# Order of row 0's and row 1's work ahead of an attention loop, and a low-rank product taken in two steps, in a two-layer kernel on eight cores

## The chip, the cores and the metric

One Trainium2 chip, eight cores, each running the same program on its own two of the sixteen batch rows. Nothing is exchanged between cores. The metric is the device time of the slowest core in microseconds (us), from single executions.

## The reference, cut to what matters

`x` is (16, 256, 128): 16 rows of 256 tokens with 128 features. It passes four sublayers, each of the form x = x + gate * f(layernorm(x) * (1 + c) + s), where s, c and gate come from a condition per row:

1. a gated scan over the 256 tokens and a 128x128 output product,
2. a choice layer: logits through rank 64 for 8 groups of 64 columns, the first largest of each group picks which of 512 hidden features are kept, relu, an output product,
3. causal attention with 16 heads of 64 and rotary positions,
4. a feed-forward layer whose two weights are both products of rank 32:

```python
P = jnp.einsum('bsd,dr->bsr', x, U1)                       # U1 128 x 32
H = jax.nn.gelu(jnp.einsum('bsr,rf->bsf', P, V1) + b1)     # V1 32 x 512
Q = jnp.einsum('bsf,fr->bsr', H, U2)
return jnp.einsum('bsr,rd->bsd', Q, V2) + b2
```

## The kernel before, in words

It is written by hand, engine by engine: TensorE, VectorE (DVE), ScalarE (ACT), GpSimd (POOL) and SyncE (SP) each have their own list of instructions in the order of the code, and semaphores between them. There is no scheduler: what stands first in the code of an engine goes first, and whatever waits holds all that stands behind it. Line numbers are those of the kernel before.

A core has two rows (0 and 1) of two token tiles of 128. Activations stand token-major in `x` (128 tokens x 128 features per tile) and, after `to_d_major` (two transposes, L866) and `modulate` (scale and shift, L331 on VectorE or L736 on ScalarE), feature-major in `hT` (128 features x 256 tokens). `normalise` (L323) gives `xn`. PSUM has eight banks of 128x512 in fp32, named by number all through the code, and each is used for many things one after the other.

Ahead of the attention loop (about 20 to 50 us) the choice layer of row 0, that of row 1 and the first attention work of row 0 are laid into one another (TensorE's list: L987 to L1015 and L1130 to L1155):

- `find_hidden(r, half)` (L920): half of the hidden features of row r, two products of 256 columns.
- `turn_hits(r, j, b)` (L926): four bf16 transposes of the hits of token tile j into bank b. VectorE finds the hits (`find_top`, `find_hits`), ScalarE copies them out (`hits_out`).
- `find_first(r, banks)` (L933): four bf16 products that leave the first of equal hits; ScalarE copies them out (`first_out`, into `picked`), VectorE joins them with the hidden features (`pick_hidden`, into `hid`).
- `feed_out(r, half)` (L942): the output product of the layer; then VectorE's `apply_gate` and `add_step`.
- `gate_products` (L852): gates of the later sublayers. `low_rank(b, which)` (L951): the product U1 V1 (`which` 0, a single product of 32 rows and 512 columns into bank 5, copied to `uv1` by ScalarE, L756) and U2 V2 (`which` 1, into bank 4, copied to `uv2`, L762). GpSimd multiplies `uv2` by row gates (`gate_down`).
- `project(u)` (L1042): queries and keys of unit u (two heads); there are 16 units, 8 for each row. `rotate_swap`, `rotate_cos` and `add_turned` on VectorE and `times_sine` and `add_turned` on GpSimd turn them by position.
- `first_v(j)` (L1140): the first 512 value columns of token tile j, into `FIRST_V_BANKS[j]`; ScalarE copies them (`first_v_out`).
- `scores(u)` (L1055), VectorE's `row_max`, ScalarE's `exps`, `turn(u)` (L1070: six transposes of the probabilities and two of the spread inverse row sums `inv_wide`), ScalarE's `turned_to_sbuf`, `weigh(u)` (L1087), VectorE's `scale_heads`, `project_out(u)` (L1113).

The loop (L1156) does for unit u: `turn(u)`, `project(u + 4)`, `scores(u + 2)`, `weigh(u)`, a slot with values of later heads, `project_out(u - 1)`. Heads 2u and 2u + 1 of a unit stand in different halves of the partitions, so their products in `scores` use 64 rows each.

The tail (L1168 to L1180). The last sublayer multiplies `hT` by `uv1` = U1 V1, made ahead, so that `up(r)` (L1017) is four products of 128 rows and 256 columns into banks 0 to 3; ScalarE takes the gelu of each as it lands (`gelus`, L828); `down(r)` (L1024) multiplies by `uv2_gated`, eight products; VectorE adds the result to `x` (`add_gated`, L564), and SyncE stores 128 KB for each row (L292). The last unit of row 1's attention is followed by its normalisation: `add_gated(ATTEND)`, statistics, `find_rstd` on GpSimd, `normalise`, two transposes, `modulate`.

`keep_warm(b, n)` (L861) issues n bf16 products of 512 columns on constant data into bank b, used by nothing.

## Time and profile before

| | us |
|---|---|
| median of three executions | 125.79 |
| lowest and highest | 125.51, 128.32 |
| the profiled execution: time | 125.64 |
| its slowest core (4): span from first to last instruction | 123.8 |
| spans of the eight cores | 121.7 to 123.8 |

The profile shows the slowest core. Its times count from that core's first instruction; the difference between 125.64 and 123.8 lies outside of that span. An fp32 product is recorded as two MATMUL records, a bf16 product or a transpose as one. The record of a product includes the pipe behind it, so records overlap: rows that merge several give start of the first to end of the last. PEld rows are weight loads. Line numbers are those of the kernel before; a buffer's trailing numbers are left out (`uv1` is `uv`, `w1` and `w2` are `w`, `u1T` stays).

### The profile page before, as it was taken

To read this page: it belongs to the slowest core of one execution; us is meant where nothing else is said; L and a number is where in the kernel's file an instruction comes from. 1 tells how busy PE (TensorE), PEld (TensorE's weight loads), DVE (VectorE), ACT (ScalarE), POOL (GpSimd) and SP (SyncE) were. 2 spreads that over 40 slices of the span, in tenths; PEclk is the share of its full clock that TensorE was granted. 3 is DMA by queue.
4 is the path that set the end of the run, shared out by engine and by line. 5 is a ranking of instruction groups with operands and counts; after the bars stand their busy time and mean duration, and the time that the engine had idled before them with its cause. 6 is when DMAs were issued, how large, how long until landed. Compare 5 with 4: busy or idle time off the path is not lost.

```text
span 123.8 us, 2508 instructions; the slowest of 8 cores (121.7 to 123.8 us)
## 1 busy us (share of the span) xinstructions
PE 113.9 (92%) x761; PEld 83.6 (68%) x762; DVE 86.9 (70%) x348; ACT 70.3 (57%) x219; POOL 63.8 (52%) x68
## 2 busy tenths in 40 slices
PE   5998989998999699899999999999999998989891
PEld 1454666764685396676786787687678666678890
DVE  6544878656699969896778669869768796744411
ACT  3224180564135726956955865775695594995350
POOL 4234170352446983788497866498489572000400
DMA  3598999200000000000000000000000000000011
GB/s 77 95 236 151 279 351 330 105 5 0 0 0 0 3 0 5 0 0 5 0 0 5 0 0 0 5 0 3 3 0 0 5 0 0 0 0 8 0 42 42
DMA packets 3741, 5.44 MB, mean 44 GB/s; under 512 B 1134, under 2 KB 2671, under 8 KB 3728
## 3 DMA queue, kind: packets, MB, share of 16 engines
q1 hardware_dynamic: 3086, 5.02, 13.0%
q10 hardware_dynamic: 578, 0.13, 1.7%
q0 software_dynamic: 64, 0.13, 0.5%
q8 instruction: 6, 0.10, 0.3%
q14 instruction: 7, 0.06, 0.1%
HBM read 5.02 MB, written 0.26 MB: 43 GB/s over the span
## 4 chain that ended last, share of the span: by engine, by line
PE 73%; DVE 10%; ACT 5%; DMA 5%; issue 3%; SPq 1%; POOL 1%; DVEq 0%; ACTq 0%
PE bank L1051 10%; PE bank L1099 9%; PE bank L1067 9%; PE bank L1079 7%; PE bank L1037 6%; PE bank L1125 6%; DMA x<-in_x_dram 5%; PE bank L946 3%; PE bank L922 3%; PE bank L1084 3%; PE bank L1029 2%; PE bank L869 2%; PE bank L907 2%; PE bank L917 2%; ACT turned L776 1%
## 5 line engine op out<-in xcount | busy, mean ns | idle before, releaser
L641 POOL TENSOR_TENSOR rope_b<-rope_s,rope_tab 128x512 f32<-128x512 f32 x16 | 20.4, 1273 | 16.5 <-DVE rope_s L460 14.4
L650 POOL TENSOR_TENSOR qk<-rope_a,rope_b 128x512 f32<-128x512 f32 x15 | 19.1, 1276 | 1.2
L588 POOL TENSOR_TENSOR rstd<-var_eps,minus_half 128x2 f32<-128x2 f32 x8 | 5.9, 742 | 25.6 <-DVE var_eps L320 25.5
L776 ACT ACTIVATE turned<-bank 128x512 f32<-128x512 f32 x32 | 17.4, 595 | 2.2 <-PE bank L1084 2.0
L1051 PE MATMUL bank<-hT,w_attn 128*128 128x256 f32 x64 | 16.5, 381 | 0.0
L1067 PE MATMUL bank<-qk 64*128 64x128 f32 (+1 forms) x128 | 14.8, 350 | 1.2 <-ACT val L802 1.2
L785 ACT ACTIVATE probs<-bank,nmax 128x256 f32<-128x256 f32 x32 | 15.4, 481 | 0.0
L481 DVE CUSTOM_DVE_ANT_0 bank<-bank,causal 128x256 f32<-128x256 f32 x32 | 14.9, 466 | 0.0
L1099 PE MATMUL bank<-turned,val 128*64 128x256 f32 (+1 forms) x128 | 13.9, 338 | 0.8 <-ACT turned L776 0.8
L783 ACT ACTIVATE probs<-bank,nmax 128x128 f32<-128x128 f32 x32 | 11.8, 368 | 3.1 <-DVE nmax L481 3.1
L1099 PEld LDWEIGHTS bank<-turned,val 128*64 128x64 f32 x128 | 8.0, 136 | 8.1 <-issue 5.9
L1079 PE MATMUL bank<-ident,probs 128*128 128x128 f32 x96 | 13.1, 273 | 0.0
L1067 PEld LDWEIGHTS bank<-qk 64*128 64x128 f32 x128 | 8.4, 186 | 6.7 <-issue 3.8
L797 ACT ACTIVATE val<-bank 128x256 f32<-128x256 f32 x12 | 4.6, 382 | 14.5 <-PE bank L1037 14.5
L1051 PEld LDWEIGHTS bank<-hT,w_attn 128*128 128x128 f32 x64 | 11.1, 190 | 1.5 <-issue 0.5
L460 DVE STREAM_SHUFFLE rope_s<-bank 128x512 f32<-128x512 f32 x16 | 11.7, 729 | 0.0
L1079 PEld LDWEIGHTS bank<-ident,probs 128*128 128x128 f32 x96 | 11.0, 141 | 0.1
L479 DVE CUSTOM_DVE_ANT_0 bank<-bank,causal 128x128 f32<-128x128 f32 x32 | 9.5, 297 | 2.1 <-PE bank L1067 1.9
L463 DVE TENSOR_TENSOR rope_a<-bank,rope_tab 128x512 f32<-128x512 f32 x16 | 10.8, 674 | 0.0
L1037 PE MATMUL bank<-w_attn,hT 128*128 128x256 f32 (+1 forms) x28 | 10.5, 458 | 0.0
L508 DVE TENSOR_TENSOR oT<-bank,turned 128x256 f32<-128x256 f32 x16 | 6.7, 420 | 2.4 <-PE bank L1099 2.4
L460 DVE LOAD_MASK_SELECT rope_s<-bank x16 | 0.2, 14 | 11.4 <-PE bank L1051 11.2
(119 smaller groups left out, 223.5 us busy)
## 6 DMA issues: line engine op xcount, KB each, us to landing
w_attn<-in_w_attn_dram SPq DMA_DIRECT2D x3, 512.0 KB, 6.8
wmod<-in_wmod_dram SPq DMA_DIRECT2D x4, 192.0 KB, 7.1
w<-in_w_dram SPq DMA_DIRECT2D x2, 256.0 KB, 7.7
rope_tab<-in_rope_dram SPq DMA_DIRECT2D x1, 512.0 KB, 8.0
woT<-in_woT_dram SPq DMA_DIRECT2D x1, 512.0 KB, 9.2
x<-in_x_dram SPq DMA_DIRECT2D x2, 128.0 KB, 4.3
out_dram<-x SPq DMA_DIRECT2D x2, 128.0 KB, 1.7
m_bias<-in_m_bias_dram SPq DMA_DIRECT2D x1, 130.0 KB
```

What stands on the lines that cost most here:

```text
L460: dve.stream_shuffle(rope_s[:, u % 2, :], project_bank(u)[:, :], SWAP).then_inc(swapped, 1)
L481: dve.tensor_tensor_reduce(s[:, P:3 * P], s[:, P:3 * P], causal[:, :], -1.0, FAR, ALU.add, ALU.min, nmax[:, h % 4, 1:2]).then_inc(nmax_don ...
L641: pool.tensor_tensor(rope_b[:, u % 2, :], rope_s[:, u % 2, :], rope_tab[:, 2:4, :].rearrange("p a t -> p (a t)"), ALU.mult)\
L650: pool.tensor_tensor(qk[:, u % QK_DEPTH, :], rope_a[:, u % 2, :], rope_b[:, u % 2, :], ALU.add)\
L776: act.activation(turned[:, h % 4, :], turn_bank(u, side)[:, :], ACT.Copy).then_inc(turned_out, 1)
L783: act.activation(probs[:, h % 4, 0:P], s[:, 0:P], ACT.Exp, bias=nmax[:, h % 4, 0:1], scale=-1.0, accum_out=rsum[:, h % 4, 0:1])
L785: act.activation(probs[:, h % 4, P:3 * P], s[:, P:3 * P], ACT.Exp, bias=nmax[:, h % 4, 1:2], scale=-1.0, accum_out=rsum[:, h % 4, 1:2]).th ...
L1037: return pe.matmul(psum, hT[:, r, tok], w_attn[:, 2, cols], start=True, stop=True)
L1051: last = pe.matmul(project_bank(u)[:, i * T:(i + 1) * T], w_attn[:, i, cols], hT[:, r, :], start=True, stop=True)
L1067: last = pe.matmul(score_bank(h)[:, at], pair[:, queries], pair[:, keys], start=True, stop=True)
L1079: pe.transpose(turn_bank(u, side)[:, cols], probs[:, h % 4, cols], ident[:, :])
L1099: last = pe.matmul(weigh_bank(u)[side, kt * P:T], val[:, t, kt, head * DH:(head + 1) * DH], turned[:, h % 4, 2 * kt * P:(2 + kt) * P], sta ...
```

## The change

Row 0's pieces ahead of the loop. On TensorE `turn_hits(0, 0)` and `turn_hits(0, 1)` stand each ahead of a `find_hidden(0, ...)` instead of behind it; `find_first(0)` ahead of the gate products; `find_hidden(1, 0)` behind `project(0)` and `turn_hits(1, 0)`; `first_v(1)` ahead of `scores(0)`, in bank 4 instead of 3; `feed_out(1)` behind `turn(0)` inside the loop. VectorE does `find_hits(1, 1)` ahead of `rotate_swap(0)`. ScalarE copies both first value tiles ahead of the first exps.

On TensorE, ahead of the loop, the code of before has (w1 `find_hidden`, ident_bf `turn_hits`, hT,w_attn `project`, w_attn,hT `first_v`, qk `scores`, w2,hid `feed_out`, ident `turn(0)`):

```order
L937 MATMUL bank4<-hitsT,first_bf 128x256 x2
L1037 MATMUL bank6<-w_attn,hT 128x512
L1067 MATMUL bank2<-qk 128x128
L1067 MATMUL bank1<-qk 128x128
L1067 MATMUL bank2<-qk 128x256
L1067 MATMUL bank1<-qk 128x256
L1037 MATMUL bank3<-w_attn,hT 128x512
L1051 MATMUL bank0<-hT,w_attn 128x256 x2
L1067 MATMUL bank3<-qk 128x128
L1067 MATMUL bank2<-qk 128x128
L1067 MATMUL bank3<-qk 128x256
L1067 MATMUL bank2<-qk 128x256
L946 MATMUL bank7<-w2,hid 128x128 x8
```

and the code of after, at the same place:

```order
L952 MATMUL bank4<-hitsT,first_bf 128x256 x2
L1055 MATMUL bank6<-w_attn,hT 128x512
L1055 MATMUL bank4<-w_attn,hT 128x512
L1085 MATMUL bank2<-qk 128x128
L1085 MATMUL bank1<-qk 128x128
L1085 MATMUL bank2<-qk 128x256
L1085 MATMUL bank1<-qk 128x256
L1069 MATMUL bank0<-hT,w_attn 128x256 x2
L1085 MATMUL bank3<-qk 128x128
L1085 MATMUL bank2<-qk 128x128
L1085 MATMUL bank3<-qk 128x256
L1085 MATMUL bank2<-qk 128x256
```

The second value product moved from behind the first scores to ahead of them and into the bank that `find_first` fills; the eight products of `feed_out(1)` moved behind the transposes of unit 0, which follow next.

The last unit. The transposes of `inv_wide` stand ahead of `project_out(13)`, and VectorE copies the last head's turned block (`last_turned`) where ScalarE copied both.

The last sublayer. `uv1` is no longer made. The weights come as `u1`, 128x128, U1 repeated four times along the columns, and `v1`, 128x128, whose partitions 32c to 32c + 31 hold V1's columns for quarter c. `reduce_up(r)` is one product, `hT` by `u1`, 256 columns into bank 4: four copies of the rank-32 result, one under the other. ScalarE (row 0) or VectorE (row 1) copies it to `hu`. `up(r)` is then four products of 32 rows each, quarter c from partitions 32c on, into bank c. ScalarE waits for all four before the first gelu. `down(0)` is no longer parted by row 1's transposes: those stand behind it and behind two fillers, and further fillers stand behind `reduce_up(0)`, `reduce_up(1)` and `up(1)`. Row 1's result goes into two banks, one for each token tile; VectorE adds them one by one; SyncE stores the first tile, ScalarE the last.

TensorE's tail before (uv1 `up`, uv2_gated `down`, ident `to_d_major` of row 1):

```order
L1125 MATMUL bank7<-woT_gated,oT 128x128 x4
L1021 MATMUL bank0<-hT,uv1 128x256
L1021 MATMUL bank1<-hT,uv1 128x256
L1021 MATMUL bank2<-hT,uv1 128x256
L1021 MATMUL bank3<-hT,uv1 128x256
L1029 MATMUL bank6<-uv2_gated,hid 128x128 x4
L869 MATMUL bank4<-ident,xn 128x128 x2
L1029 MATMUL bank6<-uv2_gated,hid 128x128 x4
L1021 MATMUL bank0<-hT,uv1 128x256
```

and after (u1 `reduce_up`, v1 `up`):

```order
L1143 MATMUL bank7<-woT_gated,oT 128x128 x4
L1029 MATMUL bank4<-hT,u1 128x256
L879 MATMUL bank3<-filler 128x512 x2
L1039 MATMUL bank0<-hu,v1 128x256
L1039 MATMUL bank1<-hu,v1 128x256
L1039 MATMUL bank2<-hu,v1 128x256
L1039 MATMUL bank3<-hu,v1 128x256
L1047 MATMUL bank6<-uv2_gated,hid 128x128 x8
L879 MATMUL bank5<-filler 128x512 x2
L884 MATMUL bank4<-ident,xn 128x128 x2
L1029 MATMUL bank4<-hT,u1 128x256
L879 MATMUL bank3<-filler 128x512 x2
```

Row 1's transposes moved from the middle of row 0's second product to behind it and two fillers, and each first product became a reducing one and four small ones.

VectorE's tail is, before:

```order
L335 TENSOR_SCALAR hT<-bank4,modT 128x256
L571 TENSOR_TENSOR x<-x,bank6 128x256
L571 TENSOR_TENSOR x<-x,bank5 128x256
```

and after:

```order
L338 TENSOR_SCALAR hT<-bank4,modT 128x256
L576 TENSOR_TENSOR x<-x,bank6 128x256
L585 COPY hu<-bank4 128x256
L590 TENSOR_TENSOR x<-x,bank5 128x128
L590 TENSOR_TENSOR x<-x,bank7 128x128
```

The copy of the reduced product is new between row 1's `hT` and its result, and the last addition is parted.

The diff, cut to its core:

```diff
 FAR = 3e38
-FIRST_V_BANKS = (6, 3)
+FIRST_V_BANKS = (6, 4)
 FEED_Y = (1, 7)
...
 SCAN_Y = (4, 3)
-DOWN_Y = (6, 5)
+DOWN_Y = ((6, 6), (5, 7))
+HU_BANKS = (4, 4)
 AHEAD = 4
...
             sp.dma_start(full(w2), a["w2"]).then_inc(s_w2, 16)
-            for dst, name in ((u1T, "u1T"), (v1, "v1"), (u2T, "u2T"), (v2, "v2"), (b1, "b1")):
+            for dst, name in ((u1, "u1"), (v1, "v1"), (u2T, "u2T"), (v2, "v2"), (b1, "b1")):
                 sp.dma_start(full(dst), a[name]).then_inc(s_rank_w, 16)
...
             sp.dma_start(full(woT), a["woT"]).then_inc(s_woT, 16)
-            for r in range(ROWS):
-                sp.wait_ge(each["x"][r], nth("x", GELU))
-                sp.dma_start(out[:, r * NT:(r + 1) * NT, :], row_tiles(r)).then_inc(s_out, 16)
-            sp.wait_ge(s_out, 16 * ROWS)
+            sp.wait_ge(each["x"][0], nth("x", GELU))
+            sp.dma_start(out[:, 0:NT, :], row_tiles(0)).then_inc(s_out, 16)
+            sp.wait_ge(each["x"][last_row], nth("x", GELU))
+            sp.dma_start(out[:, TILES - NT:TILES - 1, :], x[:, TILES - NT:TILES - 1, :]).then_inc(s_out, 16)
+            sp.wait_ge(s_out, 16 * (ROWS + 1))
...
             dve.wait_ge(s_attn_c, 32)
+            find_hits(1, 1)
             rotate_swap(0)
-            find_hits(1, 1)
             rotate_cos(0)
...
                     modulate(GELU, 0, bank[0][:, 0:T])
+            dve.wait_ge(turned_ps, 2 * UNITS)
+            dve.tensor_copy(turned[:, (2 * UNITS - 1) % 4, :], turn_bank(UNITS - 1, 1)[:, :]).then_inc(last_turned, 1)
             scale_heads(UNITS - 2)
...
             modulate(GELU, last_row, bank[4][:, 0:T])
-            for r in range(ROWS):
-                add_gated(GELU, r, bank[DOWN_Y[r]][:, 0:T])
+            add_gated(GELU, 0, bank[DOWN_Y[0][0]][:, 0:T])
+            dve.wait_ge(L[GELU]["hu_ps"][last_row], 1)
+            dve.tensor_copy(hu[:, last_row, :], bank[HU_BANKS[last_row]][:, 0:T]).then_inc(L[GELU]["hu"][last_row], 1)
+            dve.wait_ge(each["biased"][last_row], nth("biased", GELU))
+            for j in range(NT):
+                i = last_row * NT + j
+                dve.wait_ge(each["y"][last_row], nth("y", GELU) + j)
+                dve.tensor_tensor(x[:, i, :], x[:, i, :], bank[DOWN_Y[last_row][j]][:, j * P:(j + 1) * P], ALU.add)\
+                   .then_inc(each["x"][last_row], 1)
...
             copy_gates(GELU, 4, T)
-            act.wait_ge(uv_ps, 1)
-            act.activation(uv1[:, :], bank[5][:, :], ACT.Copy).then_inc(uv_copied, 1)
             act.wait_ge(each["xT"][1], nth("xT", CHOOSE))
...
             act.activation(hm[0:RANK_MASK, :], bank[5][0:RANK_MASK, 0:T], ACT.Copy).then_inc(L[CHOOSE]["hm"][1], 1)
-            act.wait_ge(uv_ps, 2)
+            act.wait_ge(uv_ps, 1)
             act.activation(uv2[:, :, :].rearrange("p c d -> p (c d)"), bank[4][:, :], ACT.Copy).then_inc(uv_copied, 1)
...
             first_v_out(0)
+            first_v_out(1)
             for h in range(2):
                 exps(h)
-            first_v_out(1)
             for u in range(UNITS):
...
                 turned_to_sbuf(u, 0)
-                turned_to_sbuf(u, 1)
+                if u < UNITS - 1:
+                    turned_to_sbuf(u, 1)
                 if u < UNITS - 2:
...
             def gelus(r):
+                act.wait_ge(L[GELU]["up"][r], FC)
                 for c in range(FC):
-                    act.wait_ge(L[GELU]["up"][r], c + 1)
                     act.activation(hid[:, r, c, :], up_place(c), ACT.Gelu_apprx_tanh, bias=b1[:, c:c + 1]).then_inc(L[GELU]["act"][r], 1)
...
             act.activation(unused[:, :], ident[:, 0:1], ACT.Gelu_apprx_tanh)
+            act.wait_ge(L[GELU]["hu_ps"][0], 1)
+            act.activation(hu[:, 0, :], bank[HU_BANKS[0]][:, 0:T], ACT.Copy).then_inc(L[GELU]["hu"][0], 1)
             act.wait_ge(s_rank_w, 80)
...
                 gelus(r)
+            act.wait_ge(each["x"][last_row], nth("x", GELU) + 1)
+            act.dma_start(out[:, TILES - 1, :], x[:, TILES - 1, :]).then_inc(s_out, 16)
...
             pe.wait_ge(narrow, 1)
+            turn_hits(0, 0, 0)
             pe.wait_ge(s_choose_w, 48)
...
             find_hidden(0, 0)
-            turn_hits(0, 0, 0)
+            turn_hits(0, 1, 5)
             pe.wait_ge(gate_copied, 4)
             find_hidden(0, 1)
-            turn_hits(0, 1, 5)
+            pe.wait_ge(narrow, 2)
+            find_first(0, (1, 2))
             gate_products(ATTEND, 4, 0)
             gate_products(GELU, 4, T)
-            pe.wait_ge(narrow, 2)
-            find_first(0, (1, 2))
-            pe.wait_ge(s_rank_w, 80)
-            low_rank(5, 0)
             pe.wait_ge(L[CHOOSE]["picked"][0], 1)
...
             pe.wait_ge(gate_copied, 8)
-            low_rank(4, 1)
-            pe.wait_ge(uv_copied, 1)
+            pe.wait_ge(s_rank_w, 80)
+            low_rank_out(4)
             reduce_h()
...
             to_d_major(ATTEND, 0, halves(bank[6]))
-            pe.wait_ge(uv_copied, 2)
+            pe.wait_ge(uv_copied, 1)
             find_logits_1(1)
-            find_hidden(1, 0)
+            def reduce_up(r):
+                pe.wait_ge(each["h"][r], nth("h", GELU))
+                pe.matmul(bank[HU_BANKS[r]][:, 0:T], u1[:, :], hT[:, r, :], start=True, stop=True)\
+                  .then_inc(L[GELU]["hu_ps"][r], 1)
...
-                pe.wait_ge(each["h"][r], nth("h", GELU))
+                pe.wait_ge(L[GELU]["hu"][r], 1)
+                if r > 0:
+                    pe.wait_ge(L[GELU]["act"][r - 1], FC)
                 for c in range(FC):
-                    pe.matmul(up_place(c), uv1[:, c * P:(c + 1) * P], hT[:, r, :], start=True, stop=True)\
-                      .then_inc(L[GELU]["up"][r], 1)
+                    rows = slice(c * RANK, (c + 1) * RANK)
+                    last = pe.matmul(up_place(c), v1[rows, :], hu[rows, r, :], start=True, stop=True)
+                last.then_inc(L[GELU]["up"][r], FC)
...
                     for j in range(NT):
-                        last = pe.matmul(bank[DOWN_Y[r]][:, j * P:(j + 1) * P], hid[:, r, c, j * P:(j + 1) * P],
-                                         uv2_gated[:, r, c, :], start=(c == 0 and j == 0), stop=(c == FC - 1),
-                                         skip_group_check=True)
-                if c == FC - 1:
-                    last.then_inc(each["y"][r], 1)
+                        last = pe.matmul(bank[DOWN_Y[r][j]][:, j * P:(j + 1) * P], hid[:, r, c, j * P:(j + 1) * P],
+                                         uv2_gated[:, r, c, :], start=(c == 0 and (j == 0 or r == last_row)),
+                                         stop=(c == FC - 1), skip_group_check=True)
+                        if c == FC - 1 and (j == NT - 1 or r == last_row):
+                            last.then_inc(each["y"][r], 1)
...
             turn_hits(1, 0, 1)
+            find_hidden(1, 0)
             find_hidden(1, 1)
...
             first_v(0)
-            scores(0)
             pe.wait_ge(L[CHOOSE]["picked"][1], 2)
             first_v(1)
+            scores(0)
             project(3)
+            scores(1)
             pe.wait_ge(L[ATTEND]["v"][0], 2)
-            scores(1)
-            pe.wait_ge(L[CHOOSE]["hid"][1], 2)
-            for half in range(2):
-                feed_out(1, half)
+            pe.wait_ge(L[CHOOSE]["hid"][1], 1)
             for u in range(UNITS - 2):
                 turn(u)
+                if u == 0:
+                    pe.wait_ge(L[CHOOSE]["hid"][1], 2)
+                    for half in range(2):
+                        feed_out(1, half)
                 if u + AHEAD < UNITS:
...
             turn(UNITS - 1)
+            project_out(UNITS - 3)
             weigh(UNITS - 2)
...
             project_out(UNITS - 1)
+            reduce_up(0)
+            keep_warm(3, 2)
             up(0)
-            down(0, range(0, 2))
+            down(0)
+            keep_warm(5, 2)
             to_d_major(GELU, 1, halves(bank[4]))
-            down(0, range(2, FC))
+            reduce_up(1)
+            pe.wait_ge(L[GELU]["act"][0], FC)
+            keep_warm(3, 2)
             up(1)
+            keep_warm(5, 2)
             down(1)
...
         "woT": i["L1_attn_wo"].T.reshape(PAIRS, P, D).transpose(1, 0, 2),
-        "u1T": i["L1_ffn_U1"].T,
-        "v1": i["L1_ffn_V1"],
+        "u1": np.tile(i["L1_ffn_U1"], (1, FC)),
+        "v1": i["L1_ffn_V1"].reshape(RANK, FC, P).transpose(1, 0, 2).reshape(FC * RANK, P),
         "u2T": i["L1_ffn_U2"].T,
```

Left out here: the buffers and semaphores that go with it, `low_rank` without its first case, and `weigh(15)`'s wait for the VectorE copy.

## Rows read from the trace of the kernel before

**Rows 1.** Cores: span of the slowest core and its mean granted TensorE clock.

```profile
core 4: 123.8 us, clock 1.000
```

**Rows 2.** Page, part 1: busy us, share of the span, instructions.

```profile
PE 113.9 (92%) x761; PEld 83.6 (68%) x762; DVE 86.9 (70%) x348; ACT 70.3 (57%) x219; POOL 63.8 (52%) x68
```

**Rows 3.** Windows, core 4, 56 to 100 us: columns in its first line.

```profile
core 4: us, PE busy (x) PEld busy (x) DVE busy (x) ACT busy (x) POOL busy (x), PEclk, DMA share, GB/s
56.00:100.00 44.00, 44.00 (x339) 33.26 (x338) 34.20 (x153) 30.41 (x110) 32.09 (x27) 1.00 0.01 2
```

**Rows 4.** Chain of waits, two units of the loop: start us, us, what.

```profile
63.65 0.65 PE bank L1079 x6
...
68.11 0.66 PE bank L1079 x6
```

**Rows 5.** Timeline, 20 to 52 us: start us, us, engine, line, operation, [idle before, releaser].

```profile
21.07 0.69 DVE L380 TENSOR_TENSOR hits<-bank,top 128x512 bf16<-128x512 f32 x1
...
23.73 0.60 PE L937 MATMUL bank<-hitsT,first_bf 128*128 128x256 bf16 x4
...
24.26 1.12 PE L953 MATMUL bank<-v,u1T 32*128 32x512 f32 x2
...
25.69 2.02 PE L946 MATMUL bank<-w,hid 128*128 128x128 f32 x16 [0.30 <-DVE hid L388]
...
33.18 1.03 PE L1051 MATMUL bank<-hT,w_attn 128*128 128x256 f32 x4
...
37.33 0.60 PE L937 MATMUL bank<-hitsT,first_bf 128*128 128x256 bf16 x4
...
37.75 1.09 ACT L733 ACTIVATE picked<-bank 128x512 bf16<-128x512 f32 x2 [0.69 <-PE bank L937]
...
38.72 0.93 PE L1067 MATMUL bank<-qk 64*128 64x128 f32 x8
...
40.92 1.29 DVE L388 SCALAR_TENSOR_TENSOR hid<-bank,picked 128x512 f32<-128x512 f32 x2
...
42.73 0.93 PE L1067 MATMUL bank<-qk 64*128 64x128 f32 x8 [1.16 <-ACT val L802]
...
43.58 2.05 PE L946 MATMUL bank<-w,hid 128*128 128x128 f32 x16
...
45.74 0.42 DVE L344 TENSOR_TENSOR step<-bank,gate 128x256 f32<-128x256 f32 x1 [1.01 <-PE bank L946]
...
50.93 0.44 PE L1084 MATMUL bank<-ident,inv_wide 128*128 128x128 f32 x2 [0.62 <-DVE inv_wide L492]
```

**Rows 6.** Timeline, 108 to 122 us, all engines.

```profile
108.91 0.44 DVE L492 STREAM_SHUFFLE inv_wide<-inv 128x256 f32<-128x256 f32 x1
...
109.27 0.61 PE L1125 MATMUL bank<-woT_gated,oT 128*128 128x128 f32 x4
...
110.03 0.87 PE L1099 MATMUL bank<-turned,val 128*64 128x256 f32 x8
...
111.25 0.87 PE L1099 MATMUL bank<-turned,val 128*64 128x256 f32 x8 [0.36 <-ACT turned L776]
...
113.19 1.89 PE L1021 MATMUL bank<-hT,uv 128*128 128x256 f32 x8
...
116.29 0.44 PE L869 MATMUL bank<-ident,xn 128*128 128x128 f32 x2 [0.32 <-DVE xn L327]
...
116.84 0.54 DVE L335 TENSOR_SCALAR hT<-bank,modT 128x256 f32<-128x256 f32 x1 [0.60 <-PE bank L869]
...
117.46 1.97 PE L1021 MATMUL bank<-hT,uv 128*128 128x256 f32 x8
...
118.11 3.94 SPq L294 DMA_DIRECT2D out_dram<-x  x2
...
118.17 1.77 ACT L831 ACTIVATE hid<-bank,b 128x256 f32<-128x256 f32 x4 [2.58 <-PE bank L1021]
...
121.25 0.42 DVE L571 TENSOR_TENSOR x<-x,bank 128x256 f32<-128x256 f32 x1 [3.17 <-PE bank L1029]
```

**Rows 7.** Page, part 5: ScalarE's copies of 128x256 out of PSUM, busy and mean ns.

```profile
L797 ACT ACTIVATE val<-bank 128x256 f32<-128x256 f32 x12 | 4.6, 382 | 14.5 <-PE bank L1037 14.5
```

28 lines of the change are left out of this document (13 added, 15 removed).

## The prediction

> **What bounds the kernel now.** First the cores and the page: core 4 is the slowest, and its TensorE is busy 92% of the span [rows 1, 2]. Then the windows: between 56 and 100 us it is busy without a gap [rows 3], and the chain of waits is there nothing but TensorE, one unit of two heads every 68.11 - 63.65 = 4.46 us [rows 4]. No instruction of a unit in that stretch is changed, so whatever the change does ahead of it counts only by how much earlier or later TensorE enters that stretch, and whatever it does behind it counts by the tail's own chain. I read the two ends in the timeline.
>
> The entry. TensorE's last long wait ahead of the stretch is at 50.93, for `inv_wide` of unit 1 [rows 5]. VectorE works without a gap from 45.74 (`apply_gate(CHOOSE, 1)`) to 50.88, and before 45.74 it had idled 1.01 for `feed_out(1)`, which began at 43.58. So the entry is set by the start of `feed_out(1)`, not by TensorE's backlog.
>
> The tail. Row 1's normalised tiles are transposed at 116.29, hT starts at 116.84 and takes 0.54, the first product starts at 117.46, the first gelu at 118.17, the second product ends just ahead of the last addition, which starts at 121.25 and takes 0.42, and the store is issued right behind it, at 121.70 (SyncE's row ends at 122.05 with that issue of 0.35) [rows 6]. The shape to see: gelus (four in 1.77) lie under the two products, TensorE is the chain.
>
> All sums are made against the profiled execution: its span 123.8 and the 1.8 around it are the 125.64 that it took, 0.15 under the median 125.79.
>
> **Front, step by step.** (1) `turn_hits(0, 1)` goes ahead of `find_hidden(0, 1)`. It needs the hits that VectorE ends at 21.07 + 0.69 = 21.76 [rows 5]; 0.10 for the semaphore, 0.22 of transposes, 0.25 to ScalarE, 0.60 for its copy and 0.14 back give `find_first(0)` at about 23.1 where it stood at 23.73. The two gate products (0.95) move behind it, under ScalarE's and VectorE's work. (2) `low_rank(5, 0)` at 24.26, a 32-row product, goes; it lay in TensorE's wait for `hid` (25.69), so its 0.86 are worth nothing, and its 0.66 copy on ScalarE was not last either. Gain so far 0.6, and it carries through row 1's choice and row 0's normalisation, all chained. (3) `find_hidden(1, 0)` (0.86) moves behind `project(0)`: that starts at 33.18 - 0.6 - 0.86, held to about 31.8 by hT: gain 1.4. (4) The 0.86 come back before `project(1)`; `find_first(1)` stands at about 36.6 instead of 37.33, gain 0.7, and ScalarE's two copies, which took 37.75 to 38.84, end near 38.12. (5) Here the gain turns. `first_v(1)` now stands ahead of `scores(0)` and writes bank 4, which `find_first(1)` filled: it waits for both copies. 38.12 + 0.14, then 0.86 + 0.10 after an idle spell, + 0.09 for the change to 64-row operands: `scores(0)` starts at S = 39.3, against 38.72. That 0.09 is today's gap: 37.33 + 0.44 + 0.86 = 38.63 against 38.72 [rows 5]. Loss 0.6.
>
> (6) From S the engines run as today: both `pick_hidden` end at 40.92 + 1.29 = 42.21, which is S + 3.5, and the inverse and its spread (0.22 and the 0.44 of 108.91 [rows 6]) end at S + 4.16. `scores(1)` (0.86) no longer waits 1.16 for ScalarE's `val` (42.73) and is done by then, and so are the six transposes of `turn(0)`, but for at most 0.1. The two of the inverse follow (0.22), to S + 4.54 = 43.85, and only then comes `feed_out(1)`, which stood at 43.58. VectorE's gate follows at 46.0 instead of 45.74 and its 5.1 us without a gap are unchanged. **Term A = +0.3** (43.85 - 43.58): turn(0) is 1.6 us earlier, which nobody waits for, and the part that somebody waits for is later. If `first_v(1)` were hidden altogether, S would be about 38.4 and A = -0.6; with a further 0.3 in (5), A = +0.6. Those are its bounds. The rank weights' loads grow by 96 KB, but land far ahead of the 27th us; cost nothing (if not, they show at `low_rank_out`, at most some tenths). `rotate_swap(0)` and `find_hits(1, 1)` change places: inside (5).
>
> **Loop exit.** `turn(15)`: the inverse is spread at 108.91 + 0.44 = 109.35, so its two transposes, now ahead of `project_out(13)` (109.27, 0.44), start at 109.4 and end by 109.7; with the product, `weigh(14)` starts at 110.2 instead of 110.03. VectorE now copies the last head (128x512 out of PSUM: 0.65 to 0.7 by half of the row at 40.92) beside ScalarE, both done near 110.6, so `weigh(15)` follows at 110.9 instead of 111.25. **Term B = -0.35**; bounds 0 (the copy late) and -0.5.
>
> **Tail.** (7) Row 1's transposes. Today they stand between the halves of `down(0)`, ready at 116.29; with B at 115.93. Now they stand behind all of `down(0)` and two fillers. `up(0)` starts at 113.19 today [rows 6], with B its place is 112.85: `reduce_up(0)` 0.43 and 0.16 to the end of the pipe; ScalarE's copy of 128x256, 0.38 [rows 7], ends at 113.82; `up(0)` starts at 113.95, its results are all there at 114.55 (two rounds of 0.22, the last one's pipe 0.38 in place of 0.22); four gelus (1.77) end at 116.35; the last quarter of `down(0)`, 0.14 + 0.45 + an idle spell's 0.1, ends near 117.05; two fillers of 0.22 (four bf16 products of 256 columns take 0.44 from 37.33) give 117.47. **Term C = +1.5** (117.47 - 115.93). Bounds: +1.1 without the fillers' cost, +1.8.
>
> (8) hT to first gelu. Today 118.17 - 117.38 = 0.79. Then: 0.08 + reduce 0.30 + pipe 0.38 + VectorE's copy 0.04 + 0.42 + 0.10, `up(1)` 0.26 + 0.38, 0.04: 2.0. **Term D = +1.2**.
>
> The value in D and C that no row shows is `up` as four products of 32 rows each in a row group of its own. The nearest rows: a single 32-row product of 512 columns costs as much as a full one (24.26), and two heads of 64 rows go side by side: `scores` moves 2 x (128 + 256) = 768 columns in 0.93, pipe included, at 38.72, where the projection's 512 columns at 33.18 take 1.03 by themselves, 0.86 and the pipe [rows 5]. I take four side by side, 0.43; upper bounds are two by two, 0.86, and one after the other, 1.73. Where a page speaks: the Trainium skill, "TensorE: Matmul & The Clock Gate", Measured speedup vs the span model, gives 3.07 for four row groups of 32 at 512 columns. By an estimate from that figure `up` would be 0.56, and the sum 0.3 higher. No row here shows it.
>
> (9) First gelu to last addition. Today 118.17 to 121.68: 3.5, products of 1.8 + 1.8 being the chain. Now the gelus are: 1.77, then 0.14, the last quarter of `down(1)` 0.43 + 0.28 of pipe, and the second of two half additions about 0.3: 2.95. **Term E = -0.55**. The fillers in front of `up(1)` and `down(1)` lie in waits of 0.7 and 0.5: nothing. If that cover were gone, 0.4 each.
>
> (10) The end. The last store is half as large and goes out on ScalarE's queue. Today 2.1 us from issue to the end of the span (121.70 to 123.8), mostly not bytes. **Term F = -0.1**, bounds 0 and -0.9.
>
> A second page bears on (7) and (8): the 0.09 ahead of 38.72 between a full and a 64-row product [rows 5] is what the Trainium skill, "TensorEngine Tiling (Array Packing)", Key Properties, calls a drain at each change of tiling mode. The tail gets four such changes on the chain; by the row they come to 0.36, which speaks against the change. I have counted half of it in the 0.10s above; with all of it the sum is 0.2 higher.
>
> **Sum.** 0.3 - 0.35 + 1.5 + 1.2 - 0.55 - 0.1 = +2.0. 125.64 + 2.0 = **127.6 us**, 1.6% slower. About 2% (2.5 us) is what a measurement of this kernel can tell from no change.
>
> **Rivals.**
> *Row groups run two by two* (slower). Place: `up(0)` and `up(1)`, both on the chain; price 0.43 each, in all +2.9, 128.5 us, 2.3%. It decides from about 0.25 more per `up`. For it: the trace shows side by side only for two. Against it: those two cost nothing extra. One after the other would be 2 x 1.3 more, 130.2 us.
> *The front's gain survives.* If `scores(0)` starts as early as find_first(1) does, with A = -0.7 to -1.0 rather than +0.3, and C near 1.1: 126.0 us. For it: 1.4 us are really gained at `project(0)`. Against it: step (5) puts 0.95 of product and a wait ahead of the one instruction that VectorE needs.
> *Clearly faster.* Needs A near -1.4 and row 1's transposes not late at all, so that the narrower product wins on TensorE what it saves, 1.3 per row: 125.64 - 1.4 - 0.35 + 1.2 - 0.55 - 0.1 = 124.4, and with `up` also shortening the wait for the transposes 123. For it: in program order TensorE's work does fall by 2 x 1.3 + 0.86 us. Against it: the tail's chain becomes ScalarE's gelus, and the first of them starts 1.4 after TensorE is free for row 0.
> *The clock drops in the tail.* The granted clock of this core is 1.000 over its whole span [rows 1], though TensorE idled 1.16 before 42.73, and the new waits are shorter. If it fell to 1.2 GHz from 117 on, about 1.6 us of product double: 129.2 us.
>
> **How the numbers follow.** Forecast as summed 0.52; two by two or one by one 0.15; clock or some other added wait in the tail 0.10; front's gain survives 0.17; clearly faster 0.06. The forecast's own range is 126.7 to 128.5, by the bounds of A (-0.6, +0.6), C (-0.4, +0.3) and F. For 8 in 10 I reach down to the surviving gain and up to two by two: 125.6 to 128.9. Slower by over 2% means over 128.15: the second and third cases and a tail of the first, 0.28. Faster by over 2% 0.04. Within 2% 0.68.
>
> **What would show it.** Right: `find_first(0)` about 0.6 earlier, `project(0)` 1.4 earlier, `scores(0)` 0.6 later, `feed_out(1)` 0.3 later; the wait for `inv_wide` of unit 1 longer than now by over 1 us; `up` in about 0.45 with four starts close together; row 1's transposes 1.1 us later on the clock of a trace shifted by A, behind the fillers; from hT to the first gelu 2.0; from the first gelu to the last addition under 3. Wrong: if unit 1's `inv_wide` comes earlier than 50.9, A is wrong; if the transposes wait for `xn` and not for TensorE's queue, C is; if `up` takes 0.9 or more, D.

## The result, and the profile after

The kernel before took 125.65 us (median of 4), the changed kernel 128.13 (median of 4, 127.61 to 128.66): ratio 1.021, 95% interval 1.015 to 1.027, slower. The forecast was 127.6, its own range 126.7 to 128.5, and the range for 8 in 10 was 125.6 to 128.9. Ratios here and below leave out executions in which one die of the chip was disturbed, so a median can lie off its ratio. The profiled execution took 127.61, against 125.64 for the profiled one of before.

Core 1 is now the slowest; its clock is whole:

```profile
core 1: 125.8 us, clock 1.000
```

Cores differ by when the input reaches them (`scan_out(1)`, the output product of row 1's first sublayer, from `woutT`, starts between 17.9 and 20.1 us in these two traces), so I read every time from the start of `scan_out(1)`: 20.11 us on core 4 of before, 19.91 on core 1 of after. From there the cores of a kernel agree within 0.06 us, unless a clock falls. "+13.07" below means so long after that start; rows of after are compared with rows of before by adding 0.2 to them.

The entry to the loop is read at TensorE's two transposes of unit 1's `inv_wide`: 50.93 in [rows 5], which is +30.82, and 51.00 in after, which is +31.10. The texts set ahead of e9 to e12 count another row under that name, VectorE's `inv_wide` for unit 2, which starts 3.37 us later in every kernel here (54.30 in before, +34.19) where no clock falls. So 3.37 is to be taken off their numbers.

The front of after, core 1, in the timeline (start us, us, engine, line, operation, [idle before, releaser]), to be read beside [rows 5]:

```profile
22.79 0.60 PE L952 MATMUL bank<-hitsT,first_bf 128*128 128x256 bf16 x4
...
24.74 2.02 PE L961 MATMUL bank<-w,hid 128*128 128x128 f32 x16 [0.46 <-DVE hid L391]
...
31.37 1.09 PE L1069 MATMUL bank<-hT,w_attn 128*128 128x256 f32 x4
...
36.30 0.60 PE L952 MATMUL bank<-hitsT,first_bf 128*128 128x256 bf16 x4
...
36.72 1.09 ACT L745 ACTIVATE picked<-bank 128x512 bf16<-128x512 f32 x2 [0.54 <-PE bank L952]
36.74 2.25 PE L1055 MATMUL bank<-w_attn,hT 128*128 128x512 f32 x4
...
38.91 0.93 PE L1085 MATMUL bank<-qk 64*128 64x128 f32 x8
...
41.72 0.93 PE L1085 MATMUL bank<-qk 64*128 64x128 f32 x8 [0.82 <-ACT probs L795]
...
43.29 0.38 PE L1100 MATMUL bank<-ident,inv_wide 128*128 128x128 f32 x2
43.51 1.95 PE L961 MATMUL bank<-w,hid 128*128 128x128 f32 x16
...
45.14 1.27 POOL L662 TENSOR_TENSOR qk<-rope_a,rope_b 128x512 f32<-128x512 f32 x1
...
45.56 0.42 DVE L347 TENSOR_TENSOR step<-bank,gate 128x256 f32<-128x256 f32 x1 [0.64 <-PE bank L961]
...
46.02 0.67 DVE L305 TENSOR_TENSOR x<-x,step 128x256 f32<-128x256 f32 x1
...
51.00 0.44 PE L1100 MATMUL bank<-ident,inv_wide 128*128 128x128 f32 x2 [1.74 <-DVE inv_wide L495]
```

To see: everything up to `find_first(1)` is early, row 0's first projection by 1.6 us (+13.07 before, +11.46 now), and at `scores(0)` the gain is gone (+18.61, +19.01). TensorE then runs ahead again and waits for unit 1's `inv_wide`, 1.74 us where it was 0.62. Its release comes 0.28 later than before (+31.10, +30.82), so the early work was worth nothing at the entry to the loop. The row that I had not foreseen is the addition at 46.02: 0.67 us for what takes 0.42.

The loop's exit and the tail, same core and columns, beside [rows 6]:

```profile
109.47 0.44 PE L1100 MATMUL bank<-ident,inv_wide 128*128 128x128 f32 x2
...
109.94 0.69 DVE L565 COPY turned<-bank 128x512 f32<-128x512 f32 x1 [0.53 <-PE bank L1100]
...
110.28 1.52 PE L1117 MATMUL bank<-turned,val 128*64 128x256 f32 x16
...
112.88 0.60 PE L1029 MATMUL bank<-hT,u 128*128 128x256 f32 x2
113.08 0.42 DVE L576 TENSOR_TENSOR x<-x,bank 128x256 f32<-128x256 f32 x1 [0.81 <-PE bank L1143]
...
113.51 0.38 ACT L846 ACTIVATE hu<-bank 128x256 f32<-128x256 f32 x1 [1.57 <-PE bank L1029]
...
113.95 0.71 PE L1039 MATMUL bank<-hu,v 32*128 32x256 f32 x8
...
114.79 1.57 ACT L842 ACTIVATE hid<-bank,b 128x256 f32<-128x256 f32 x4 [0.90 <-PE bank L1039]
115.32 0.60 DVE L330 TENSOR_SCALAR xn<-x,mean_var,rstd 128x128 f32<-128x128 f32 x2 [0.81 <-POOL rstd L600]
...
115.41 2.02 PE L1047 MATMUL bank<-uv_gated,hid 128*128 128x128 f32 x16 [0.74 <-ACT hid L842]
...
117.27 0.59 PE L879 MATMUL bank<-filler 128*128 128x512 bf16 x2
...
117.70 0.38 PE L884 MATMUL bank<-ident,xn 128*128 128x128 f32 x2
118.19 0.54 DVE L338 TENSOR_SCALAR hT<-bank,modT 128x256 f32<-128x256 f32 x1 [2.27 <-PE bank L884]
...
119.53 0.42 DVE L585 COPY hu<-bank 128x256 f32<-128x256 f32 x1 [0.47 <-PE bank L1029]
120.00 0.31 PEld L1039 LDWEIGHTS bank<-hu,v 32*128 32x128 f32 x8 [0.58 <-DVE hu L585]
...
120.79 1.56 ACT L842 ACTIVATE hid<-bank,b 128x256 f32<-128x256 f32 x4 [4.43 <-PE bank L1039]
...
121.41 2.02 PE L1047 MATMUL bank<-uv_gated,hid 128*128 128x128 f32 x16
123.31 0.49 DVE L590 TENSOR_TENSOR x<-x,bank 128x128 f32<-128x128 f32 x2 [3.36 <-PE bank L1047]
...
123.83 0.35 ACTq L851 DMA_DIRECT2D out_dram<-x  x1
```

To see: row 1's normalised tiles are ready at 115.92 (`xn`, 115.32 + 0.60), and their transposes start at 117.70; what holds them is TensorE's queue. Then a chain through three engines (TensorE, VectorE, TensorE, ScalarE) runs from hT to the first gelu: 118.73 to 120.79, 2.06 us, against 0.79 before. From row 1's attention addition to the start of the last addition it is 113.08 to 123.52 (the second half of the pair at 123.31), 10.44 us; before it was 7.86.

### The profile page after: what moved, and what is told of

It is laid out like the page before. It is cut to its first block, busy times and chain, and to the rows that moved or that the text cites. A ratio compares the mean times of both kernels' runs of the same rounds, so it can differ in the third digit from the quotient of the medians.

```text
span 125.8 us, 2533 instructions; the slowest of 8 cores (123.9 to 125.8 us)
## 1 busy us (share of the span) xinstructions
PE 112.0 (89%) x772; PEld 80.6 (64%) x772; DVE 88.7 (70%) x351; ACT 69.7 (55%) x218; POOL 64.0 (51%) x68
## 4 chain that ended last, share of the span: by engine, by line
PE 74%; DVE 9%; ACT 5%; DMA 5%; issue 3%; SPq 1%; DVEq 0%; ACTq 0%
PE bank L1069 10%; PE bank L1117 10%; PE bank L1085 9%; PE bank L1097 8%; PE bank L1055 6%; PE bank L1143 6%; DMA x<-in_x_dram 5%; PE bank L1100 3%; PE bank L1047 3%; PE bank L961 3%; PE bank L937 3%; PE bank L922 2%; PE bank L932 2%; PE bank L884 2%; PE bank L918 1%
## 5 line engine op out<-in xcount | busy, mean ns | idle before, releaser
L786 ACT ACTIVATE turned<-bank 128x512 f32<-128x512 f32 x31 | 16.9, 596 | 1.3 <-PE bank L1100 1.0
L879 PE MATMUL bank<-filler 128*128 128x512 bf16 x20 | 7.3, 480 | 1.4 <-DVE filler L407 1.4
```

The lines of the kernel that those rows point to most:

```text
L786: act.activation(turned[:, h % 4, :], turn_bank(u, side)[:, :], ACT.Copy).then_inc(turned_out, 1)
```

## The experiments

Twelve kernels ran, each beside the kernel before on the same chip.

**The two halves of the change.** e1 is before with the new order alone, e2 the changed kernel with the old order.

```
e1: turn_hits(0, 0) first, gates behind find_first(0), find_hidden(1, 0) behind project(0),
    first_v(1) ahead of scores(0) in bank 4, feed_out(1) behind turn(0); low_rank(5, 0) kept, old tail
e2: that order undone; all else as in the changed kernel
```

> The kernel before with the reordering ahead of the loop alone (the tail and U1 V1 as before). My theory (step 6): scores(0) later, feed_out(1) 0.3 later, unit 1's inverse 0.3 later, so +0.3 us against before (ratio 1.001 to 1.005), project(0) about 1.4 earlier all the same. Rival (the front's gain survives): -0.7 to -1.4 us. If the mean clock of some cores is below 0.99 here and TensorE's rows are twice as long somewhere behind 49 us, the longer idle time ahead of unit 1's inverse is what costs the further 0.5 us that the changed kernel's median shows over its profiled execution.

> The changed kernel with the order ahead of the loop as before: exit of the loop, two-step product, fillers and parted store alone. My theory (terms B to F): +1.7 to +2.0 us against before. Rival (the tail gains, the front loses): below before. If cores with a mean clock below 0.99 show here and not in e1, the lower clock belongs to the tail's waits.

e1: ratio 1.014 (1.003 to 1.026). e2: ratio 1.015 (1.006 to 1.024), as expected. In steps: e2 reaches unit 1's `inv_wide` at +30.82, just as before, though its front has no `low_rank(5, 0)`; row 1's attention addition is 0.38 earlier (+92.91 against +93.29) and the tail 10.44, as in after. e1 missed its expectation of 0.3 us: it reaches `inv_wide` at +31.65, which is 0.83 later than before and 0.55 later than after (+31.10). The only work of the front that stands between e1 and after is `low_rank(5, 0)` with its copy. In the old order this product is free; in the new one `hid` is there while it still runs, and its time is paid. `feed_out(0)` starts behind it at +5.36 (e1, core 0):

```profile
23.15 1.12 PE L953 MATMUL bank<-v,u1T 32*128 32x512 f32 x2
...
24.20 2.05 PE L946 MATMUL bank<-w,hid 128*128 128x128 f32 x16
```

In after, without the product, it waits for `hid` and starts at +4.83 (the row at 24.74), in before at +5.58. So the new order alone costs 0.83, and the low-rank product taken away gives 0.55 of it back. The clock tells the two apart as well: all four executions of e1 had a core with a mean clock below 0.99 and none of e2's four, which speaks against the tail as what lowers it.

**The tail: fillers, and the place of row 1's transposes.**

```
e3: all keep_warm(...) of the tail removed
e4: -  down(0); keep_warm(5, 2); to_d_major(GELU, 1, ...)
    +  down(0, range(0, 2)); to_d_major(GELU, 1, ...); down(0, range(2, FC))
```

> The changed kernel without its eight new fillers. My theory: only the pair ahead of row 1's transposes is on the chain, so -0.4 us against the changed kernel, +1.6 to +2.1 against before, all TensorE rows at the higher clock. Rival (the fillers hold the clock): TensorE's rows in the tail twice as long on some cores, and as slow as the changed kernel or slower.

> The changed kernel with row 1's two transposes back between the halves of down(0), and the pair of fillers ahead of them gone. My theory (term C, step 7): the transposes start at 116.3 instead of 117.7, hT 1.4 earlier and everything behind it too: -1.4 us against the changed kernel, +0.6 to +1.1 against before. Rival (the gelus or GpSimd's rstd hold row 1 anyway): -0.4 or less.

e3: ratio 1.023 (1.013 to 1.034), no gain, though its tail is shorter by 0.39 (10.05). Three of its eight cores, in four of five executions, ran at a reduced clock, in the trace at 52 to 53 us and not in the tail; more on this below. e4: ratio 1.012 (1.000 to 1.025), tail 9.11, 1.33 shorter than after where 1.4 was expected. In its timeline (core 4, tail; its clock had fallen at 51 us and was whole again):

```profile
115.58 1.13 PE L1047 MATMUL bank<-uv_gated,hid 128*128 128x128 f32 x8 [0.75 <-ACT hid L842]
116.54 0.38 PE L884 MATMUL bank<-ident,xn 128*128 128x128 f32 x2
116.76 1.06 PE L1047 MATMUL bank<-uv_gated,hid 128*128 128x128 f32 x8
...
117.65 0.68 PE L1029 MATMUL bank<-hT,u 128*128 128x256 f32 x2
...
119.63 1.57 ACT L842 ACTIVATE hid<-bank,b 128x256 f32<-128x256 f32 x4 [3.10 <-PE bank L1039]
```

To see: the transposes stand between the two halves of the product, and the second half of `down(0)` lies in the wait for hT. From the transposes to the first gelu it is 3.09 us here (116.54, 119.63) and 3.09 in after (117.70, 120.79). The tail lost 2.58 in all (10.44 against 7.86). So 1.33 of it, half, is the place of the transposes with the two fillers ahead of them (0.39 of it, by e3), and the other 1.25 is left for the step through rank 32 and what comes with it.

**The entry: which order would have kept the gain.**

```
e5: after, with keep_warm(7, 6) ahead of the wait for unit 1's inverse
e6: after, with scores(0) ahead of first_v(1), and exps(0), exps(1) ahead of the second copy
e7: e6, with feed_out(1) ahead of turn(0)
```

> The changed kernel with scores(0) ahead of first_v(1) (bank 4 stays) and ScalarE's second value copy behind the first exps, as before. Step (5) of my prediction: scores(0) about 1.2 us earlier than in the changed kernel, feed_out(1) about 0.7 earlier (turn(0) now waits for the second value copy), unit 1's inverse with it: -0.7 us against the changed kernel. Rival: the chain from scores(0) is not what sets the entry of the loop: no change.

> As the one before, and feed_out(1) ahead of turn(0) again. Step (6): feed_out(1) starts right behind scores(1), about 2 us earlier than in the changed kernel, VectorE's idle time ahead of its gate goes, and unit 1's inverse comes 1.5 to 2.0 us earlier: -1.7 us against the changed kernel or more (the clock no longer falls), about +0.2 us against before. Rival: another engine (GpSimd's rotation, ScalarE) sets the entry then: -0.7 us.

e6: ratio 1.007 (1.003 to 1.012). `scores(0)` comes at +17.79 instead of +19.01 and `inv_wide` at +29.98 instead of +31.10: 1.1 us come back, more than the 0.7 expected. This is step (5) shown: the value product, which waits for its bank, stood in the way of the scores (e6 keeps bank 4, so it is the order that counts). e7: 1.015 (1.004 to 1.027). `feed_out(1)` starts 1.3 us earlier than in e6 (+21.45 against +22.73), but `inv_wide` only 0.09 (+29.89): 1.2 earlier than in after, where 1.5 to 2.0 was expected, and the time missed its expectation by more than 1 us. Three of e7's four executions had a core below 0.99 and one of e6's ten, which fits e7's longer time. Where the entry's gain went, the traces say. First e6, then e7, core 0 of each:

```profile
42.77 1.27 POOL L662 TENSOR_TENSOR qk<-rope_a,rope_b 128x512 f32<-128x512 f32 x1
43.53 0.42 DVE L347 TENSOR_TENSOR step<-bank,gate 128x256 f32<-128x256 f32 x1 [0.98 <-PE bank L961]
43.99 0.43 DVE L305 TENSOR_TENSOR x<-x,step 128x256 f32<-128x256 f32 x1
```

```profile
42.60 0.42 DVE L347 TENSOR_TENSOR step<-bank,gate 128x256 f32<-128x256 f32 x1
42.96 1.26 POOL L662 TENSOR_TENSOR qk<-rope_a,rope_b 128x512 f32<-128x512 f32 x1
43.06 1.45 DVE L305 TENSOR_TENSOR x<-x,step 128x256 f32<-128x256 f32 x1
```

To see: in e6 the residual addition starts near the end of GpSimd's addition and takes 0.43. In e7 it starts 0.10 behind GpSimd's start and takes 1.45; it ends 0.29 after GpSimd's end (44.51 against 44.22). In after it is the same with less overlap: GpSimd to 46.41, the addition to 46.69, 0.28 behind it, 0.67 us long. In before the two do not overlap, and it takes 0.42 (core 4):

```profile
44.94 1.27 POOL L650 TENSOR_TENSOR qk<-rope_a,rope_b 128x512 f32<-128x512 f32 x1
46.20 0.42 DVE L302 TENSOR_TENSOR x<-x,step 128x256 f32<-128x256 f32 x1
```

The addition reads both of its operands from SBUF; the gate product beside it, which reads one from PSUM, is 0.42 long also where it lies wholly beside GpSimd's (45.56 in after). The Trainium skill, "SBUF — State Buffer", SBUF: two separate sides, says that such a VectorE operation and one of GpSimd that reads SBUF exclude each other for the whole instruction. The trace agrees with it (1.45 for 0.43), but for the end: the addition ends 0.28 to 0.29 behind GpSimd's, and not a whole 0.43. So VectorE's gain was held until GpSimd was through. No run moves GpSimd's addition alone; what speaks for this cause is that the same end comes out at three different starts (after, e7, e12 below).

**Front, exit and store without the new products.** e8 is before with the front of e7 (but `low_rank(5, 0)` kept), the exit and the halved last addition and store; e9 has only exit and store; e10 is e8 with six fillers in the wait for unit 1's inverse; e11 is e10 with `low_rank(5, 0)` behind `feed_out(0)`; e12 is e10 with that product in the place of four of the six fillers.

```
e8:   -  FIRST_V_BANKS = (6, 3)                  +  FIRST_V_BANKS = (6, 4)
      +  turn_hits, find_first(0), find_hidden(1, 0) and find_hits(1, 1) in the order of after
      +  wait for the value copies behind feed_out(1), not ahead of scores(1)
e8, e9: +  last head's copy on VectorE, project_out(UNITS - 3) behind turn(UNITS - 1)
        +  DOWN_Y = ((6, 6), (5, 7)), last addition and store in halves; up, down as before
e10:  +  if u == 1:
      +      pe.wait_ge(each["gated"][1], nth("gated", CHOOSE))
      +      keep_warm(7, 6)
         pe.wait_ge(inv_done, u + 1)
e11:  -  low_rank(5, 0)                # ahead of the wait for picked
      +  low_rank(5, 0)                # behind feed_out(0, 1)
e12:  -  low_rank(5, 0)                # in the front
      +  keep_warm(7, 2); low_rank(7, 0)   # in that wait; ScalarE copies it behind exps(5)
```

> The kernel before with that repaired front (turn_hits, find_first and project(0) early, first_v(1) in bank 4 behind scores(0), feed_out(1) ahead of turn(0)), the changed kernel's exit of the loop (term B, VectorE copies the last head) and its parted last addition and store, but U1 V1 as one matrix and the tail's order of before. Sum: -1.6 (front) - 0.35 (B) - 0.3 (store): 2.0 to 2.4 us faster than before, ratio 0.982. Rival: the front's gain is again given back at the loop's entry: -0.6 us.

> The kernel before with two parts of the change alone: the loop exit (last head's copy on VectorE, project_out(13) behind turn(15)) and the last addition and store in halves. Its front and its tail's products are those of before. Steps expected from the start of scan_out: feed_out(1) at +23.5 and inv_wide of unit 1 at +34.2, both as before; row 0's attention addition at +92.9 (0.38 earlier); last addition 7.9 behind it, as before; span's end 2.3 after the start of the last addition instead of 2.6. If my theory of the granted clock holds (it falls behind the new front's longer wait for unit 1's inverse) no core shows a fall near 52 us, and the median is 0.6 under before: ratio 0.995. Rival: the falls come with anything that makes the kernel denser; then cores with a granted clock under 0.99 are as many as with the front (one or more in most executions) and the ratio is 1.00.

> e8_front_exit_store with six filler products (512 columns, bank 7, about 1.3 us) ahead of the transposes of unit 1's inverse, where TensorE waits 1.9 us. Nothing else is changed. Steps expected as in e8: inv_wide of unit 1 at +33.8, attention addition at +92.5, last addition 7.9 behind. If the clock falls there because of that wait, no core shows a fall near 52 us and the median comes down to that of e8's undisturbed executions, 124.1 to 124.8, ratio 0.99. Rival: the falls come all the same (or the falls near 9 us and the late arrival of the input carry the median): ratio 0.997 as e8.

> e10_front_exit_fill with low_rank(5, 0) behind feed_out(0, 1) instead of ahead of the wait for picked. Prediction's step (2) held its 0.86 us for hidden; e1 against e6 say that in the new order it costs some 0.3 to 0.55 because find_first(0) now comes late enough that feed_out(0) queues behind it. If so, feed_out(0) starts as soon as hid is there, and unit 1's inv_wide comes at +33.3 to +33.5 (0.3 to 0.5 earlier than e10's). Rival: the 0.86 is only moved, ahead of row 1's transposes and reduce_h, which row 1's choice waits for: inv_wide at +33.8 or later.

> e10_front_exit_fill with low_rank(5, 0) taken out of the front altogether: it writes bank 7 in the wait ahead of unit 1's inverse, in place of four of the six fillers, and ScalarE copies its result behind exps(5), where it idles 1.3 us. Expected from the start of scan_out, by the difference that the same product made between e1 and e6: find_first(1) +16.4 (0.55 earlier than e10), scores(0) +17.8, feed_out(1) +21.45. VectorE's addition x + step of row 1 (426 ns alone) should start near +24.1 but not end before +25.58, that is 0.29 behind GpSimd's addition of qk, which runs from +24.03 to +25.29: it then takes 1.45 us as in e7, e8 and e10, and inv_wide of unit 1 comes at +33.26, only 0.54 earlier than in e10; attention addition +91.98, last addition 7.92 behind it. Ratio 0.988 to 0.989. Rival 1: the length of that addition has nothing to do with GpSimd; then it takes 0.43 and inv_wide comes near +32.2. Rival 2: ScalarE's copy (0.66) is late for unit 1 or 2 and TensorE stalls behind it; then inv_wide is as said but the attention addition comes later than +92.2.

| kernel | ratio, 95% | transposes of unit 1's `inv_wide` | attention addition, row 1 | from there to last addition |
|---|---|---|---|---|
| before | 1 | +30.82 | +93.29 | 7.86 |
| after | 1.021 (1.015 to 1.027) | +31.10 | +93.19 | 10.44 |
| e8 | 0.997 (0.992 to 1.002) | +30.43 | +92.52 | 7.92 |
| e9 | 0.993 (0.989 to 0.997) | +30.82 | +92.91 | 7.92 |
| e10 | 0.993 (0.988 to 0.997) | +30.43 | +92.52 | 7.92 |
| e11 | 1.004 (1.001 to 1.008) | +30.94 | +93.03 | 7.92 |
| e12 | 0.981 (0.973 to 0.990) | +29.89 | +91.98 | 7.92 |

e9 shows that exit and store are a gain by themselves: 0.38 at the exit, as B said, and 0.2 at the end. e8 was a miss, 0.997 for the 0.982 expected. Its front brings 0.39 at the entry where I had 1.6: `low_rank(5, 0)` is kept, which e12 below shows to cost 0.54, and VectorE's addition takes 1.45 beside GpSimd's as in e7. Those 0.39 should still have made it better than e9 and did not. In 7 of its 10 executions one to four cores had a mean clock below 0.99 (e9: in 1 of 12); the three without took 124.1 to 124.8, about 1.0 under such executions of before (125.6), which is what its steps add up to. e8's core 6 against its core 4, in windows (columns in the first line), from the wait on; core 6 starts `scan_out(1)` 0.3 us earlier:

```profile
core 6: us, PE busy (x) PEld busy (x) DVE busy (x) ACT busy (x) POOL busy (x), PEclk, DMA share, GB/s
48.00:52.00 4.00, 2.29 (x17) 1.67 (x16) 3.46 (x16) 3.04 (x10) 3.21 (x4) 0.98 0.00 0
52.00:55.00 3.00, 3.00 (x17) 1.64 (x14) 2.83 (x13) 0.69 (x4) 2.39 (x2) 0.50 0.00 0
```

```profile
core 4: us, PE busy (x) PEld busy (x) DVE busy (x) ACT busy (x) POOL busy (x), PEclk, DMA share, GB/s
48.00:52.00 4.00, 2.31 (x16) 1.61 (x15) 3.47 (x16) 2.77 (x9) 3.49 (x4) 1.00 0.00 0
52.00:55.00 3.00, 3.00 (x27) 2.30 (x28) 2.95 (x15) 1.67 (x9) 2.11 (x2) 1.00 0.00 0
```

To see: both idled for 1.7 us in the window from 48; core 6 is then granted 0.50, which is 1.2 GHz, and has 17 records of products where core 4 has 27. Its attention addition comes at +94.13 instead of +92.52, 1.6 us late. e10 fills that wait (core 5):

```profile
48.00:52.00 4.00, 3.61 (x25) 2.25 (x25) 3.46 (x16) 3.04 (x10) 3.22 (x4) 1.00 0.00 0
52.00:55.00 3.00, 3.00 (x28) 2.30 (x26) 2.96 (x14) 1.67 (x9) 2.37 (x2) 1.00 0.00 0
```

In 9 of e10's 12 executions no core was below 0.99 (e8: 3 of 10), no core of its trace falls there, and its steps are those of e8 to 0.02. Its time, 0.993, lies under e8's 0.997, but the intervals overlap, so that the fillers help is likely and not shown.

e11 was a miss: moved behind `feed_out(0)`, the product stands ahead of row 1's transposes, and everything from `find_first(1)` on is 0.5 late (+17.45 against e10's +16.95); the rival named there was the right one. Its time, 1.004 against 0.993, lost more than that: all twelve of its executions had cores below 0.99. e12 takes it out of the front and hits each step within 0.02: `find_first(1)` +16.40, `feed_out(1)` +21.46, `inv_wide` +29.89 (33.26 less 3.37), attention addition +91.98. Its rows, core 0:

```profile
43.56 1.27 POOL L659 TENSOR_TENSOR qk<-rope_a,rope_b 128x512 f32<-128x512 f32 x1
43.65 1.46 DVE L304 TENSOR_TENSOR x<-x,step 128x256 f32<-128x256 f32 x1
```

The addition again ends 0.28 behind GpSimd's, the price foretold from e7. e12 has the lowest ratio of the study, but it rests on three of seven executions, 123.78, 124.10 and 124.29, and before was slower beside it than beside the others (executions without a fallen core: median 126.4, elsewhere 125.3 to 125.6). The best of before beside it took 125.30, which puts e12 some 1.0 to 1.5 us ahead; its steps say 1.3 at the attention addition and 0.2 at the end.

**Fillers in after.** 

> The changed kernel with six products on constant data (1.3 us) in TensorE's wait for unit 1's inverse, into bank 7 behind VectorE's last read of it. Theory now: TensorE idles 1.9 us there (0.8 before), and in some executions the granted clock of some cores then falls to 1.2 GHz for 3.4 us, which is the part of the loss that the sum of steps does not have. Then no core's mean clock is below 0.99 from 20 us on and the median is 0.4 to 0.7 us under the changed kernel's 128.1. Rival (the drop comes from elsewhere, the median's 0.5 is chance): no change beyond 0.2 us and clocks of 0.986 as before.

e5: ratio 1.022 (1.012 to 1.031), the same as after. Its trace has the steps of after (`inv_wide` +31.10) and no fall at 50 us, yet two of its four executions had cores below 0.99, and in the trace the one that fell did so at 9.4 us, ahead of all that is changed. Its expectation, 0.4 to 0.7 less, was missed.

## Why the prediction came out as it did

The time, 128.13, lies 0.5 above the forecast and inside its own range of 126.7 to 128.5. (The bounds given for A, C and F do not make that range; added to the forecast they give 125.5 to 128.3.) The profiled execution took 127.61, the forecast to the hundredth, but only because its slowest core got its input 0.2 earlier than before's. By terms, read from the start of `scan_out(1)`:

| term | forecast | measured | from |
|---|---|---|---|
| A, entry | +0.3 | +0.28 | `inv_wide` +30.82 to +31.10 |
| B, exit | -0.35 | -0.38 | e2's and e9's attention addition |
| C, row 1's transposes | +1.5 | +1.7 | 4.62 behind that addition, 2.90 before |
| D, hT to first gelu | +1.2 | +1.3 | 2.06 against 0.79 |
| E, first gelu to last addition's end | -0.55 | -0.5 | 3.01 against 3.5 |
| F, end | -0.1 | -0.2 | 2.02 behind the last addition's end, against 2.18 |

The sum, with hT 0.05 nearer to the transposes, is +2.2 per core against a forecast +2.0; the medians lie 2.5 apart. Three of after's four executions had 2 to 5 cores with a mean clock of 0.986, which fits the rest, but e5 did not prove it.

**Right.** (3), (4) and (5): the projection 1.6 early (1.4 said), `find_first(1)` 0.8 early (0.7), and then `scores(0)` late (0.4; 0.6 said). e6 undoes (5) alone and gets 1.1 back. In (7) the transposes wait for TensorE's queue, not for `xn`. In (8) the row groups do run four at a time: the four products of row 0 start within 20 ns of each other, at 113.95, and the first gelu follows 0.84 behind. Two by two would have been 0.43 more; that rival is out, and so is "one after the other". But `up` is not free of loss: its second four start 0.32 behind the first, where I had 0.22, and its results are all there after 0.71 (113.95 to 114.29 + 0.37), where I had 0.60. The estimate by the Trainium skill, "TensorE: Matmul & The Clock Gate", Measured speedup vs the span model, 0.56 in place of 0.43, makes that 0.73: the trace agrees with it. My row of two heads side by side says the same when it is read to its end, and I misread it as "those two cost nothing extra". By the projection beside it, 768 columns two by two would be 0.65 and the pipe's 0.17, 0.82; the row is 0.93, which is the same 0.11 too much.

**Right in size by luck, wrong in how.** A. I had `feed_out(1)` 0.27 late, all by TensorE's order. It is 0.12 late, and the VectorE addition behind it starts only 0.03 later than before; the rest, 0.25, is that addition held by GpSimd (0.67 for 0.42). e6 has the same addition clear of GpSimd at 0.43, e7 pays 1.45. I had written "VectorE's 5.1 us without a gap are unchanged" and never asked whether an instruction in them grows when it is moved against another engine. Step (6) also has `turn(0)` 1.6 us early; it is 2.7 (+22.67 against +25.36).

**Wrong.** Step (2), "worth nothing". True of before and of e2, false in the order that the change makes: there the product is worth 0.55 (e1 against after). I had priced the product against the wait of before and not against the one that (1) leaves, which is 0.75 earlier (`feed_out(0)` at 24.74 + 0.2, against 25.69 before). The sum came out because the reordering's own price, 0.83 where I had 0.3, was under-sized by the same amount. That is luck: two errors of about 0.55 with opposite signs.

**Mis-sized.** C by 0.2: I let four gelus (1.77) end the chain and a last quarter of `down(0)` follow. With all four inputs there at once the gelus come every 0.36 (1.57 in all), and `down(0)`, 115.41 to 117.27, is bound by its eight products (16 records) and ends 0.91 behind them where I had 0.69. The first gelu of row 0 starts 0.17 later than I had it by the same chain: 0.11 of that is `up`, and 0.13 lie between the last result and the gelu where I had 0.04; its shorter gelus give that back before `down(0)` ends. In E `down(1)` is bound in the same way.

**The rival on the clock** had the right event in the wrong place: I looked for it from 117 us on. It comes at the loop's entry, on one to three cores of a trace, where the new front made TensorE's wait 1.74 us for 0.62. In no trace does it come in the tail ahead of TensorE's last product, not even in e3, which has no fillers. The tail's fillers, 0.39 us on the chain, bought nothing that a run here shows.
